# Bias additions one head group later, projection pieces cut in three, and a split wait for query tiles

**Trace summary.** How to read it: one execution, slowest core, us unless ns; L and a number is a source line. 1 busy time by engine, 2 the same in 40 slices (tenths; PEclk the granted TensorE clock), 3 DMA queues, 4 the chain that set the end, 5 groups by cost and what they waited for, 6 DMA issues and landing times. The chain is left out here.

```text
span 3802.2 us, 72202 instructions
## 1 busy us (share of the span) xinstructions
PE 3574.0 (94%) x27674; PEld 1585.8 (42%) x27674; DVE 2776.0 (73%) x7453; ACT 2534.1 (67%) x2967; POOL 1027.0 (27%) x1690
## 2 busy tenths in 40 slices
PE   2799999999999999999999659999999999999998
PEld 1233333333333333333332136666666666666665
DVE  8678778877887788778873357776777777777776
ACT  0799999999999999999999623333333333333332
POOL 4332333333333323332331122222222211122220
PEclk7899999999999999999999879999999999999999
DMA  3333333333333333333331143333333433333331
GB/s 82 70 70 70 71 81 82 70 71 81 82 66 75 82 79 62 81 81 80 62 79 34 47 87 90 90 90 90 90 90 90 90 90 90 90 85 87 85 85 48
DMA packets 600887, 296.85 MB, mean 78 GB/s; under 512 B 482384, under 2 KB 583392, under 8 KB 600544
## 3 DMA queue, kind: packets, MB, share of 16 engines
q1 hardware_dynamic: 575024, 222.10, 26.6%
q0 software_dynamic: 18432, 67.12, 7.6%
q10 hardware_dynamic: 7088, 3.02, 0.3%
HBM read 140.14 MB, written 34.60 MB: 46 GB/s over the span
## 5 line engine op out<-in xcount | busy, mean ns | idle before, releaser
L409 ACT ACTIVATE prob<-psS 128x1024 f32<-128x1024 f32 x2048 | 1945.8, 1026 | 191.0 <-PE psS L707 180.3
L719 PE MATMUL psO<-prob,v_stat 128*32 128x512 f32 x8192 | 1093.1, 606 | 30.7 <-ACT prob L409 30.7
L1081 ACT ACTIVATE sig<-psG,unscale 128x512 f32<-128x512 f32 x384 | 263.9, 687 | 877.2 <-PE psG L1372 876.8
L707 PE MATMUL psS<-qk 64*128 64x512 f16 x4096 | 776.2, 385 | 50.3 <-DMA qk<-parts 26.5
L707 PEld LDWEIGHTS psS<-qk 64*128 64x128 f16 x4096 | 197.1, 93 | 1035.2 <-ACT prob L409 958.9
L1158 DVE TENSOR_TENSOR hid<-hid 128x512 f16<-128x512 f32 x384 | 294.3, 766 | 415.5 <-ACT hid L1060 415.5
L1372 PE MATMUL psG<-xT,w_f 128*128 128x512 f16 x2304 | 561.5, 380 | 23.3 <-DVE w_f L1152 23.3
L1384 PE MATMUL psD<-w_f,hid 128*128 128x256 f16 x4608 | 565.6, 273 | 0.9 <-DVE hid L1158 0.9
L1372 PE MATMUL psU<-xT,w_f 128*128 128x512 f16 x2304 | 560.0, 379 | 0.0
L1384 PEld LDWEIGHTS psD<-w_f,hid 128*128 128x128 f16 x4608 | 450.8, 98 | 134.8 <-DVE hid L1158 1.2
L1372 PEld LDWEIGHTS psU<-xT,w_f 128*128 128x128 f16 x2304 | 225.6, 98 | 272.2 <-issue 0.6
(11 more groups left out here) (189 smaller groups left out, 3462.7 us busy)
## 6 DMA issues: line engine op xcount, KB each, us to landing
spread<-comb_rows POOLq DMA_DIRECT2D x128, 512.0 KB, 10.4
x_tile<-in_L_attn_x SPq DMA_DIRECT2D x64, 256.0 KB, 3.4
y<-in_L_attn_x SPq DMA_DIRECT2D x16, 1024.0 KB, 7.1
x<-y SPq DMA_DIRECT2D x16, 1024.0 KB, 4.3
x_scaled<-x SPq DMA_DIRECT2D x32, 512.0 KB, 15.5
xb<-x SPq DMA_DIRECT2D x32, 512.0 KB, 11.0
out<-yb SPq DMA_DIRECT2D x32, 512.0 KB, 2.9
qk<-parts SPq DMA_TRANSPOSE x128, 4.6
```

Source lines behind the costliest of these rows:

```text
L409: nc.scalar.activation(prob[:, n % 8, :], psS[:, n % 2, :], ACT.Exp, scale=DH ** -0.5 / (QS * QS)).then_inc(exp_done, 1)
L707: mm = pe.matmul(psS[:, n % 2, 512 * e:512 * e + 512], qk[r, par, 1, pair, P * s:P * s + P], qk[r, par, 0, pair, 512 * h:512 * h + 512], s ...
L719: mm = pe.matmul(psO[32 * j:32 * j + 32, h, :], vstat[:, s, j].rearrange("p a d -> p (a d)"), prob[:, (4 * s + 2 * h + j // 2) % 8, 512 * ...
L1081: nc.scalar.activation(sig[:, c % 2, :], psG[:, c % 2, :], ACT.Silu, scale=unscale[:, 0:1]).then_inc(sig_done, 1)
```

**Old kernel.**

| what | value |
|---|---|
| time, median of 3 runs (range) | 3806.19 us (3799.41 to 3807.53) |
| profiled execution: time, span | 3803.89 us, 3802.2 us |
| mean granted TensorE clock | 0.977 |
| TensorE (PE) busy, whole span | 3574.0 us, 94% |
| VectorE (DVE) busy | 2776.0 us, 73% |
| ScalarE (ACT) busy, of it the exponentials | 2534.1 us, 67%; 1945.8 us in 2048 instructions |
| GpSimd (POOL) busy | 1027.0 us, 27% |
| exponentials: first and last start | 117.3 us, 2019.5 us |

**Reference program.**

```python
q = quat_norm(quat_linear(x, qW, qb))      # four components of 64 features
k = quat_norm(quat_linear(x, kW, kb))
v = quat_linear(x, vW, vb)
scores = jnp.einsum('bthd,bshd->bhts', q_, k_) * scale      # 16 heads of 16
scores = scores + jnp.mean(jnp.sin(J[:T])) * 0.1
attn = jax.nn.softmax(scores, axis=-1)
out = jnp.einsum('bhts,bshd->bthd', attn, v_).reshape(B, T, D)
...
x = _layernorm(x + quat_linear(out, oW, ob))
```

**Patch.** Three things are done. GpSimd adds the output bias in the second head group (hg 1) of a sequence in place of the first. Each query-key and value projection, until now two halves in two slots with an empty slot between them, becomes a quarter, a half and a quarter in three slots in a row. At the start of a sequence TensorE waits for the first four transposed token tiles ahead of score step 0, and for all eight ahead of score step 2, in place of all eight ahead of step 0.

```diff
--- before.py
+++ after.py
@@ -223,8 +223,7 @@
         NOG = len(OGROUPS)
 
 
-        PIECES = {0: "qk a", 2: "qk a", 3: "out 0", 4: "out 0", 6: "qk b", 8: "qk b", 9: "out 1", 10: "out 1", 12: "v", 14: "v"}
-        PART = {0: 0, 2: 1, 3: 0, 4: 1, 6: 0, 8: 1, 9: 0, 10: 1, 12: 0, 14: 1}
+        PIECES = {0: ("qk a", (0,)), 1: ("qk a", (1, 2)), 2: ("qk a", (3,)), 3: ("out 0", (0,)), 4: ("out 0", (1,)), 6: ("qk b", (0,)), 7: ("qk b", (1, 2)), 8: ("qk b", (3,)), 9: ("out 1", (0,)), 10: ("out 1", (1,)), 12: ("v", (0,)), 13: ("v", (1, 2)), 14: ("v", (3,))}
 
         @block.sync
         def _(sp):
@@ -377,7 +376,7 @@
                     stage_v(g, hg, par, s, hg == 0 and edge == "first")
                 if pairs_ahead(hg, edge):
                     split_x(g + 5, (hg + 1) % 2)
-                if hg == 0:
+                if hg == 1:
                     pool.wait_ge(y_loaded, b * 16 + 16)
                     for s in range(ST):
                         nc.gpsimd.tensor_tensor(ysb[:, par, s], ysb[:, par, s], bo[:], ALU.add).then_inc(y_biased, 1)
@@ -669,16 +668,16 @@
         @block.tensor
         def _(pe):
 
-            def project(slot, tiles, buf, banks, done, part=None):
-
-                for c in range(4) if part is None else (2 * part, 2 * part + 1):
+            def project(slot, tiles, buf, banks, done, part=range(4)):
+
+                for c in part:
                     for xp, wp in ((0, 0), (1, 0), (0, 1)):
                         for e in range(2):
                             r = slice(64 * e, 64 * e + 64)
                             mm = pe.matmul(banks[:, e, 0:D], xT[r, buf, xp, tiles[e], c, :], wqkv[r, wp, c, slot, :],
                                            start=(c == 0 and xp == wp), stop=(c == 3 and wp == 1), tile_position=(64 * e, 0),
                                            skip_group_check=True)
-                if part != 0:
+                if 3 in part:
                     mm.then_inc(done, 1)
 
             def out_proj(n, hp, i, part):
@@ -745,8 +744,8 @@
                 n, two = products(hg, b, edge)
                 hp = (hg // 2 - 1) % 2
                 ua, ub = (g + 4) * 2, (g + 4) * 2 + 1
-                piece, part = PIECES[slot], PART.get(slot)
-                opens = part != 1
+                piece, part = PIECES[slot]
+                opens = 0 in part
                 if prep and piece == "qk a":
                     if opens:
                         pe.wait_ge(x_turned, 16 * (g + 5))
@@ -772,15 +771,15 @@
                             DV_V.wait(pe, ua - 1, "v")
                         elif opens:
                             added(n, two[k] - 1)
-                        out_proj(n, hp, two[k], part)
+                        out_proj(n, hp, two[k], part[0])
 
             def body(g, hg, b, par, edge):
                 first = hg == 0 and edge == "first"
-                if hg == 0:
-                    for k in range(2):
-                        pe.wait_ge(turned[k], 16 * (b * 4 + 4))
                 for s in range(ST):
                     for j in range(4):
+                        if hg == 0 and s == 0 and j in (0, 2):
+                            for k in range(2):
+                                pe.wait_ge(turned[k], 16 * (b * 4 + (4 if j else 2)))
                         scores(g, hg, par, s, j, first)
                         if j == 1 and not (first and s == 0):
                             if s == 0:
```

**Estimate beforehand.** TensorE sets the attention's pace, ScalarE's exponentials close behind; with arithmetic unchanged, only waits can move. 3806 - 31 - 2 + 8 = 3781 us; predicted 3779 us, 8 in 10 between 3750 and 3800.

**Outcome.** Faster: a run takes 1.0% less time than it did.

| | before | after |
|---|---|---|
| time, median (range) | 3806.19 us (3799.41 to 3807.53) | 3765.16 us (3764.78 to 3765.18) |
| ratio to before | | 0.9899 (95% interval 0.988 to 0.9919) |
| profiled execution: time, span | 3803.89 us, 3802.2 us | 3765.18 us, 3763.4 us |

What follows compares the result with a forecast made beforehand.

Steps and rivals of the forecast that it cites:

- 31 us off for the bias additions: GpSimd's additions wait for y ahead of hg 1's values; moving them removes 16 TensorE waits, 30.7 us in all.
- 2 off for the query wait: At the attention's start, step 2 still needs all tiles: two score steps earlier at best, about 2 us off.
- 8 on for the pieces: Projection slots: slot 15 waits longer behind a quarter, 0.1 to 0.2 us more in each of 60 groups.
- The alternative, smoother pieces: In the attention, smoother pieces remove a group's three waits, 0.5 us in 60 groups: about 3743 us; no separate chance given.
- The way to slower: Additions delay VectorE's norms in hg 1, hg 2's first pv waits, pieces cost 0.2 us a group: about 3816 us; slower 0.07.

**Why the prediction was right in direction, and where its sizes were off.**

The forecast was 3779 us; its terms, 31 us off for the bias additions, 2 off for the query wait and 8 on for the pieces, add up to 3781. The time is 3765.2 us, inside the forecast range of 3750 to 3800.

The main cause is the wait for y, the residual tile that the output bias is added to. GpSimd does its work in program order. Before, its eight additions stood in the first head group of a sequence ahead of the copies that stage the next group's values; the load of y was issued behind a transpose that waits for GpSimd's own split of x, so that the additions waited some 10 us for it, and TensorE's first product with the values of the second head group stood still behind them. With the additions in the second head group, and nothing else changed, the kernel took 3765.0 us against 3804.1; with the additions left where they were and only the load of y issued earlier, 3764.1. Either edit removes the wait, and each alone gives 39 to 40 us. The Trainium skill, "PSUM — Partial Sum Buffer", states the rule behind it in the section "Engine vs sequencer instructions": the queues of ScalarE, VectorE and GpSimd are strict FIFO. By that rule, copies that need nothing of y wait for y; the trace agrees, the last addition ending at 1046.02 us and the first copy starting at 1046.11:

```profile
1046.11 0.24 POOL L371 COPY v_stat<-v_all 128x64 f32<-128x64 f32 x1
```

The step that failed is the size of this term: 31 us forecast, 39 measured. The forecast took TensorE's idle time ahead of that product as the whole price, and counted 16 stalls with 30.7 us; they are 15 with 30.2, as the sixteenth wait is a 0.5 us one at the end of the attention. The trace of before shows two prices more. ScalarE, before, in two such groups; a group has 32 score steps with one exponential each, and the lines go from step 2 to step 14, which starts the last line of either group, with the stall ahead of step 4:

```profile
915.04 1.94 ACT L409 ACTIVATE prob<-psS 128x1024 f32<-128x1024 f32 x2 [0.19 <-PE psS L707]
919.91 1.02 ACT L409 ACTIVATE prob<-psS 128x1024 f32<-128x1024 f32 x1 [2.94 <-PE psS L707]
...
930.86 11.50 ACT L409 ACTIVATE prob<-psS 128x1024 f32<-128x1024 f32 x12 [0.20 <-PE psS L707]
...
1043.79 1.94 ACT L409 ACTIVATE prob<-psS 128x1024 f32<-128x1024 f32 x2 [0.20 <-PE psS L707]
1047.88 1.94 ACT L409 ACTIVATE prob<-psS 128x1024 f32<-128x1024 f32 x2 [2.15 <-PE psS L707]
1050.07 7.70 ACT L409 ACTIVATE prob<-psS 128x1024 f32<-128x1024 f32 x8 [0.25 <-PE psS L707]
1057.97 11.50 ACT L409 ACTIVATE prob<-psS 128x1024 f32<-128x1024 f32 x12 [0.20 <-PE psS L707]
```

In the later group the gap is 2.15 us, but steps 2 to 14 take 1057.97 - 1043.79 = 14.18 us, against 11.70 without a stall: 2.48 us, so 0.33 more than the gap, of which 0.25 is a second wait of ScalarE at 1050.07. In the earlier one it is 930.86 - 915.04 = 15.82 us, 4.1 more than without a stall, for a gap of 2.94. What it adds is TensorE's clock. The same stretch, before, by windows (length, then busy us and instructions of each engine, then the granted clock of TensorE), and TensorE's timeline in it:

```profile
core 0: us, PE busy (x) PEld busy (x) DVE busy (x) ACT busy (x) POOL busy (x), PEclk, DMA share, GB/s
910.64:914.60 3.96, 3.89 (x40) 1.20 (x36) 1.39 (x3) 3.93 (x5) 2.98 (x5) 1.00 1.02 142
915.28:917.77 2.49, 0.01 (x2) 0.03 (x1) 0.18 (x1) 1.69 (x2) 2.49 (x8) 1.00 0.39 87
917.77:919.26 1.49, 1.49 (x8) 0.16 (x10) 0.00 (x0) 0.00 (x0) 1.49 (x11) 0.65 0.00 0
919.26:920.94 1.68, 1.68 (x17) 1.01 (x16) 0.00 (x0) 1.02 (x1) 0.67 (x5) 0.50 0.00 0
...
922.53:926.47 3.94, 3.94 (x38) 1.31 (x34) 3.53 (x14) 3.59 (x5) 0.00 (x0) 1.00 0.02 4
```

```profile
909.64 1.06 PE L719 MATMUL psO<-prob,v_stat 128*32 128x512 f32 x8
...
917.77 1.55 PE L719 MATMUL psO<-prob,v_stat 128*32 128x512 f32 x8 [2.49 <-ACT prob L409]
919.26 0.61 PE L707 MATMUL psS<-qk 64*128 64x512 f16 x2
```

TensorE ran at the full granted clock, 2.4 GHz, stood idle for 2.49 us, and then ran at 0.65 and 0.50, which is the fall to 1.2 GHz, before it rose again: a product with the values took 1.55 us where it had taken 1.06, a pair of score products 0.61 for 0.39. Four of the 15 stalls were followed by such a stretch and cost 3.4 to 4.1 us each, about 15 us in all; eleven were not and cost their gaps of 18.9 us plus 0.33 each, about 22.5. Together that is some 37 of the 39 us; the other 2 lie at the start of the attention, at the starts of the second to fourth sequence and in three groups behind a second head group.

The pieces (each projection cut into a quarter, a half and a quarter) were forecast to cost 8 us, on the ground that an empty slot, one without a piece between its two score steps, waits longer for the exponential behind a quarter. They cost 5: without them the rest of the change took 3760.0 us, and the attention ended 5.6 us earlier. The mechanism is the one forecast. Groups take 31.24 us in place of 31.15; the last empty slot takes 1.88 us where 1.61 is its time without a wait and 1.78 what a waiting one took before. A part the forecast did not name runs both ways: the quarter behind an empty slot now waits too (1.96 us against 1.86), and three slots with a projection hold 1.86 + 2.19 + 1.86 = 5.91 us of work where two halves and an empty slot held 2.19 + 1.61 + 2.19 = 5.99. Over a group these two cancel within 0.02 us, so that the 0.09 is the last slot's. The alternative, smoother pieces that remove the three waits of each group, would have given 60 times 0.5 us; it is refuted, as the waits stayed. Alone, with the stall still there, the pieces took 5 us off (3798.9 against 3804.1), which no step of the forecast held. The only execution of them with a trace took 3805.9 us, with some 34 us lost to the stalls in place of 37.5 and 0.09 us more in each group, so the 5 us stay open.

The query wait, split so that two score steps of a sequence can start before all its transposed tiles are there, was forecast at 2 us and gave 3.5 by the end of the attention, 5 by the medians. At the start, as forecast, step 2 still sets the pace. ScalarE after:

```profile
105.41 1.02 ACT L408 ACTIVATE prob<-psS 128x1024 f32<-128x1024 f32 x1 [92.73 <-PE psS L706]
111.46 1.02 ACT L408 ACTIVATE prob<-psS 128x1024 f32<-128x1024 f32 x1 [5.03 <-PE psS L706]
116.99 1.02 ACT L408 ACTIVATE prob<-psS 128x1024 f32<-128x1024 f32 x1 [4.51 <-PE psS L706]
118.70 1.02 ACT L408 ACTIVATE prob<-psS 128x1024 f32<-128x1024 f32 x1 [0.68 <-PE psS L706]
121.11 11.46 ACT L408 ACTIVATE prob<-psS 128x1024 f32<-128x1024 f32 x12 [1.39 <-PE psS L706]
```

and before:

```profile
117.30 1.02 ACT L409 ACTIVATE prob<-psS 128x1024 f32<-128x1024 f32 x1 [104.53 <-PE psS L707]
119.00 4.77 ACT L409 ACTIVATE prob<-psS 128x1024 f32<-128x1024 f32 x5 [0.68 <-PE psS L707]
```

The first exponential starts 11.9 us earlier, but the third, at 116.99, is only some 3 us earlier than before (there the second of the run from 119.00), and the fifth, at 121.11, only 0.7. TensorE's granted clock was still 0.50, which is 1.2 GHz, from 117 to 121 us, where before it was 1.00 from 120 us on. With the additions moved in both kernels, the one with the split wait is ahead by 1.1 us at the end of the first group. The forecast left out three later sequences, which make the other 2.4 us: with the additions alone ScalarE still stood still for 0.54, 0.80 and 0.76 us at the starts of the second to fourth sequence, and with the split wait it does not.

The way to slower, additions that hold up VectorE's norms in the second head group, did not happen: they end 5 us before the group does, and between 300 and 1900 us TensorE waits for VectorE nowhere.

**What to carry to other kernels.**

When an engine stalls on data that is small and cheap, look at what stands ahead of it in the producer's queue: here a 6 us piece of work with a late load as its operand held up copies that needed neither, and moving it, or issuing the load earlier, was worth the same 1%. Price a stall from start to start over the stretch until the pace is normal again, not by the idle time alone. Where TensorE writes two buffers ahead of a consumer, as here, spreading filler work more evenly won nothing once the stall was gone (it cost 5 us), because the wait in an empty slot is for the consumer's step two back, and a shorter filler ahead of it reaches that wait sooner.

**What the runs showed of the hardware.**

In the kernel before, TensorE's granted clock fell after idle stretches of 1.94, 2.01, 2.03 and 2.49 us in a stream otherwise without a pause, but not after another of 2.01 us nor after the longest, of 2.54 us, so how long it stood idle does not tell alone which stall is followed by a slow stretch. In all four cases the clock was still 1.00 in the idle stretch and fell to 0.50 only 0.4 to 1.1 us after work had resumed. The Trainium skill, "TensorE: Matmul & The Clock Gate", section "What's actually happening", says that there are two clock states, half and full rate; the trace agrees, with 0.50 and 1.00 in windows that lie inside one state and values between only in windows that hold a change.
